# Two attention phases: another order of the score units and row units, transposes and second value stretch one step later

## What was changed

Score units are issued in the order 2, 1, 4, 3, 0, 5, row units in the order 4, 5, 2, 3, 0, 1. The transposes and the second value stretch move from behind step 3 to behind step 4. All engines follow the same order, and the counts they wait for are computed from positions in place of unit numbers. The steps of a group, with columns per head:

| step | before: scores, rows | after: scores, rows |
|---|---|---|
| 0 | u0 512, u3 512 | u2 384+128, u3 512 |
| 1 | u1 512, u4 384+128; first stretch | u1 512, u0 512; first stretch |
| 2 | u2 384+128, u5 384+128 | u4 256, u1 256 |
| 3 | u3 384+128, u0 512; transposes, second stretch | u3 384+128, u4 384+128 |
| 4 | u4 256, u1 256 | u0 512, u5 384+128; transposes, second stretch |
| 5 | u5 256, u2 256 | u5 256, u2 256 |

```diff
--- before.py
+++ after.py
@@ -672,27 +672,30 @@
 UNITS = 6
 PTW = 1280
 PT_AT = [0, 512, 1024, 896]
-PV_TURNS = [(1, 0, 256), (3, 256, 512)]
+SCORE_ORDER = [2, 1, 4, 3, 0, 5]
+ROW_SEQ = [4, 5, 2, 3, 0, 1]
+PV_TURNS = [(1, 0, 256), (4, 256, 512)]
 LEAD = 9
-MAXT_AT = 3
-PV_NEEDS = [max(u for u in range(UNITS) for kb, _ in KEYS[u // 2] if kb * P < q1) + 1 for _, q0, q1 in PV_TURNS]
+MAXT_AT = 4
+SCORE_POS = {u: i for i, u in enumerate(SCORE_ORDER)}
+PV_NEEDS = [max(SCORE_POS[u] for u in range(UNITS) for kb, _ in KEYS[u // 2] if kb * P < q1) + 1 for _, q0, q1 in PV_TURNS]
 
 
 def row_unit(n):
 
-    return [(n // UNITS, n % UNITS)] if n < UNITS * NGRP else []
-
-
-SCORE_AT, ROW_AT, UNIT_AT = {}, {}, {}
+    return [(n // UNITS, ROW_SEQ[n % UNITS])] if n < UNITS * NGRP else []
+
+
+SCORE_AT, ROW_AT = {}, {}
 for _n in range(LEAD):
     for _i in range(2):
-        ROW_AT[_n // UNITS, _n % UNITS, _i] = len(ROW_AT)
+        ROW_AT[_n // UNITS, ROW_SEQ[_n % UNITS], _i] = len(ROW_AT)
     if _n == UNITS - 1:
         ROW_AT[0, UNITS, 0] = len(ROW_AT)
 for _G in range(NGRP):
     for _k in range(UNITS):
         for _i in range(2):
-            SCORE_AT[_G, _k, _i] = len(SCORE_AT)
+            SCORE_AT[_G, SCORE_ORDER[_k], _i] = len(SCORE_AT)
             for _H, _u in row_unit(LEAD + UNITS * _G + _k):
                 ROW_AT[_H, _u, _i] = len(ROW_AT)
         if _k == MAXT_AT and _G + 1 < NGRP:
@@ -753,7 +756,7 @@
                 if part == 0:
                     if SCORE_AT[G, u, i] >= 4:
                         pe.wait_ge(x_ok, SCORE_AT[G, u, i] - 3)
-                    if u == 0 and i == 0:
+                    if u == SCORE_ORDER[0] and i == 0:
                         pe.wait_ge(row_ok, ROW_AT[G, UNITS, 0] + 1)
                 kb, o = KEYS[u // 2][part]
                 o -= SPAN[u // 2][0]
@@ -768,7 +771,7 @@
                 if part == 0:
                     if ROW_AT[G, u, i] >= 4:
                         pe.wait_ge(row_ok, ROW_AT[G, u, i] - 3)
-                    if streamed and u == 0 and i == 0 and gq == 0:
+                    if streamed and u == ROW_SEQ[0] and i == 0 and gq == 0:
                         pe.wait_ge(g.heads_ld[b], 16 * (5 if b else 6))
                 t, o = ROWS[u][part]
                 w = (t + 1) * P
@@ -778,7 +781,7 @@
                     mm.then_inc(row_ps, 1)
 
             def maxT(G):
-                pe.wait_ge(row_ok, max(ROW_AT[G, UNITS, 0] - 3, ROW_AT[G, UNITS - 1, 1] + 1))
+                pe.wait_ge(row_ok, max(ROW_AT[G, UNITS, 0] - 3, ROW_AT[G, ROW_SEQ[-1], 1] + 1))
                 for t in range(4):
                     last = nc.tensor.transpose(ps[:, row_bank(G, UNITS, 0), t * P:(t + 1) * P], mx[:, G % 2, t, :], g.idf[:, :])
                 last.then_inc(row_ps, 1)
@@ -814,7 +817,7 @@
                     maxT(0)
             for G in range(NGRP):
                 for k in range(UNITS):
-                    step([(G, k)], row_unit(LEAD + UNITS * G + k))
+                    step([(G, SCORE_ORDER[k])], row_unit(LEAD + UNITS * G + k))
                     if k == MAXT_AT and G + 1 < NGRP:
                         maxT(G + 1)
                     for x, turn in enumerate(PV_TURNS):
@@ -847,8 +850,8 @@
             for n, (G, u, i) in enumerate(SCORE_AT):
                 b, gq = G // HG, G % HG
                 if u < UNITS:
-                    act.wait_ge(e_ps, 2 * UNITS * G + 2 * u + i + 1)
-                    if u == 0 and i == 0 and G >= 2:
+                    act.wait_ge(e_ps, 2 * UNITS * G + 2 * SCORE_POS[u] + i + 1)
+                    if u == SCORE_ORDER[0] and i == 0 and G >= 2:
                         act.wait_ge(pv_ok, len(PV_TURNS) * (G - 1))
                     o, w = SPAN[u // 2]
                     nc.scalar.activation(PT[:, G % 2, 2 * (u % 2) + i, o:o + w], ps[:, e_bank(G, u, i), 0:w], ACT.Exp, scale=SCALE).then_inc(x_ok, 1)
@@ -860,7 +863,7 @@
         @block.gpsimd
         def _(pool):
             for G in range(NGRP):
-                for u in range(UNITS):
+                for u in SCORE_ORDER:
                     for part, (kb, o) in enumerate(KEYS[u // 2]):
                         if part == 0:
                             pool.wait_ge(x_ok, SCORE_AT[G, u, 1] + 1)
```

## What the kernel has to compute

```
layer 0: q, k, v = x@Wq, l2norm(x@Wk), x@Wv; rope(q), rope(k)
         v = kernel_regression(k, v, beta) in chunks of 64; k = k*beta
layer 1: q = x@w[:D].T, one k and one v for all 16 heads
both:    scores = einsum(q, k) * 0.25; causal mask
         attn = softmax(scores); out = (attn @ v) @ Wo
then layer norm, a feed-forward part (layer 0: dense, layer 1: 8 experts,
         the best one is taken), layer norm
```

## Baseline

| | |
|---|---|
| median of three runs | 1048.63 us |
| profiled execution | 1044.79 us (span 1043.1 us) |
| TensorE busy (matmuls) | 862.9 us, 83% |
| VectorE busy | 605.0 us, 58% |
| ScalarE busy | 459.4 us, 44% |
| GpSimd busy | 288.2 us, 28% |

### Profiler output for the unedited kernel

One profiled execution on the slowest core, in us unless ns is written; L12 is line 12 of the kernel. 1 busy time (PEld: TensorE's weight loads), 2 busy tenths in 40 slices (PEclk: granted clock), 3 DMA queues, 4 the chain that ended last, 5 costly groups with the idle time before them and its releaser, 6 DMA issues. The chain is left out here.

```text
span 1043.1 us, 22638 instructions
## 1 busy us (share of the span) xinstructions
PE 862.9 (83%) x8503; PEld 611.2 (59%) x8503; DVE 605.0 (58%) x2052; ACT 459.4 (44%) x1082; POOL 288.2 (28%) x538
## 2 busy tenths in 40 slices
PE   6874914899968999998999889969889999987884
PEld 3542913777746666657886345534466666576462
DVE  1874695465547878746343634450278878475264
ACT  2573511000003666663232876463246766655054
POOL 0770311355532333330001300000023333340635
PEclk9996556655557999999788999878879999998788
DMA  5055453513210263002000000000000000092461
GB/s 124 1 116 115 123 176 119 108 38 81 55 37 2 50 177 63 2 2 91 1 1 23 6 0 1 1 0 1 1 1 2 2 3 2 2 237 84 173 255 49
DMA packets 54437, 60.48 MB, mean 58 GB/s; under 512 B 9050, under 2 KB 40248, under 8 KB 54073
## 3 DMA queue, kind: packets, MB, share of 16 engines
q1 hardware_dynamic: 43976, 44.31, 15.8%
q10 hardware_dynamic: 7488, 6.85, 2.5%
q0 software_dynamic: 2864, 7.89, 2.2%
HBM read 29.75 MB, written 25.99 MB: 53 GB/s over the span
## 5 line engine op out<-in xcount | busy, mean ns | idle before, releaser
L837 DVE CUSTOM_DVE_ANT_0 l_masked_scores<-psum,mask_q_rows 128x128 bf16<-128x128 f32 (+3 forms) x512 | 220.0, 488 | 60.2 <-PE psum L776 60.2
L854 ACT ACTIVATE l_probs<-psum 128x512 f32<-128x512 f32 (+1 forms) x384 | 171.7, 530 | 75.9 <-PE psum L762 75.8
L868 POOL TENSOR_SCALAR_AFFINE_SELECT l_probs<-l_probs 128x256 f32<-128x256 f32 x256 | 101.5, 409 | 358.1 <-ACT l_probs L854 352.8
L776 PE MATMUL psum<-kb_heads,q_heads 32*128 32x384 f32 (+3 forms) x512 | 93.5, 488 | 10.4 <-DVE l_neg_max_rows L828 8.7
L776 PE MATMUL psum<-l_k_heads,l_q_heads 32*128 32x384 f32 (+3 forms) x512 | 93.8, 492 | 4.4 <-DVE l_neg_max_rows L828 2.7
L762 PE MATMUL psum<-l_q_and_max,l_k_heads 32*128 32x384 f32 (+3 forms) x512 | 91.6, 462 | 0.0
L762 PE MATMUL psum<-l_q_and_max,kb_heads 32*128 32x384 f32 (+3 forms) x512 | 90.9, 457 | 0.0
L796 PE MATMUL psum<-l_probs,rows_32k 128*32 128x256 f32 (+1 forms) x1536 | 82.5, 347 | 1.1 <-POOL l_probs L868 1.1
L776 PEld LDWEIGHTS psum<-kb_heads,q_heads 32*128 32x128 f32 x512 | 58.9, 197 | 18.0 <-DVE l_neg_max_rows L828 8.9
L641 POOL TENSOR_TENSOR v_new_and_ones<-v_and_k_rows 32x128 f32<-32x128 f32 x128 | 54.9, 446 | 49.1 <-DVE v_and_k_rows L618 45.5
L776 PEld LDWEIGHTS psum<-l_k_heads,l_q_heads 32*128 32x128 f32 x512 | 59.5, 198 | 12.0 <-DVE l_neg_max_rows L837 3.9
(11 more groups left out here) (351 smaller groups left out, 1684.7 us busy)
## 6 DMA issues: line engine op xcount, KB each, us to landing
sorted_scratch<-l1p_zeros SPq DMA_DIRECT2D x23, 257.0 KB, 7.1
gram_scratch<-rows_32k SPq DMA_DIRECT2D x4, 1024.0 KB, 5.2
rows_32k<-v_new_and_ones SPq DMA_DIRECT2D x64, 64.0 KB, 2.6
x_rows<-in_L_attn_x_dram SPq DMA_DIRECT2D x16, 128.0 KB, 6.7
heads_scratch<-rows_32k SPq DMA_DIRECT2D x2, 1024.0 KB, 5.4
heads_scratch<-q_kb_T SPq DMA_DIRECT2D x2, 1024.0 KB, 6.0
inverse_scratch<-block_inv SPq DMA_DIRECT2D x2, 1024.0 KB, 4.0
q_heads<-heads_scratch SPq DMA_DIRECT2D x2, 1024.0 KB, 7.0
```

The source lines that it names most:

```text
L776: mm = nc.tensor.matmul(ps[:, row_bank(G, u, i), o:o + w], QT(b, gq)[r, t * P:(t + 1) * P], KT(b, gq)[r, 0:w], start=True, stop=True)
L837: last = nc.vector.tensor_tensor_reduce(out=junk[:, n % 4, o:o + w], in0=ps[:, row_bank(G, u, i), o:o + w], in1=g.maskq[:, N - w:N], scale ...
L854: nc.scalar.activation(PT[:, G % 2, 2 * (u % 2) + i, o:o + w], ps[:, e_bank(G, u, i), 0:w], ACT.Exp, scale=SCALE).then_inc(x_ok, 1)
L868: last = nc.gpsimd.affine_select(out=d, in_=d, pattern=[[0, 2], [1, P]], compare_op=ALU.is_ge, fill=0.0, base=0, channel_multiplier=-1)
```

## A guess before measuring

TensorE was taken to bound the kernel where the change acts; 0.71 plus up to 0.31, less 0.1 to 0.3 us, gave about 0.75 us per group, 23 us over some 31 groups: 1025.5 us, between 1016 and 1040.

## Timing with the edit

New time over old: 0.9759, so faster.

| | before | after |
|---|---|---|
| median | 1047.43 us (1042.82 to 1048.93, 4 runs) | 1020.97 us (1014.7 to 1023.45, 4 runs) |
| ratio | | 0.9759, 95% interval 0.9719 to 0.9799 |
| span of the profiled execution | 1043.1 us | 1021.7 us |
| first row matmul to last result copy, layer 0 | 164.6 us | 152.8 us |
| the same, layer 1 | 165.1 us | 153.4 us |

The last rows are worked out from the first start of the row matmuls and the last start of the result copies in each phase. The two attention phases lost 23.5 us; the rest took 2.1 us longer. Each such sum comes from one profiled execution.

The account below looks back on a forecast made before the run.

Parts of the forecast that it names:

- The wait at the transposes: Transposes of the maxima waiting for VectorE, 0.71 us per group; issuing the last row unit sooner should make it all but vanish.
- The ScalarE gap: A weight load of the scores waiting for ScalarE, 0.31 us per group; said to be mostly removed.
- the units just ahead of the transposes: VectorE's reads would no longer have two 512-column units and two of 384+128 in unbroken succession ahead of the transposes' bank.
- The pairing is unchanged: Clause on TensorE: matmul work and the pairing of the quarters of the array stay as before; no size given.
- The cover behind the transposes: TensorE's transposes, values and one short step, about 3.0 us, cover VectorE's 2.75 us, so next scores barely wait.
- the other side: Short cover makes scores wait about 1 us per group for the query tile: 1058 us; chance of slower 0.08.
- The sum: Per group, 0.71 plus up to 0.31, less 0.1 to 0.3, gives about 0.75 us; over some 31 groups 23 us.
- new waits: Small waits the new order might add, set at 0.1 to 0.3 us per group against the gain.

## Afterwards

### Why the prediction was right, and where its reasons fell short

The forecast was 1025.5 us, between 1016 and 1040; the kernel took 1020.97 us. **The main cause:** the new orders and placement together keep VectorE from holding TensorE back. The evidence is a pair of kernels in which VectorE read only 128 columns of each block and left the rest out of the maximum. In a steady group (from the third interval between query and maximum tiles to the last but one of a phase, 24 in all) that took 0.69 us off the kernel before (9.27 to 8.58) and 0.03 us off the kernel after (8.35 to 8.32). So of the 0.92 us that a steady group lost by the change, 0.66 are VectorE's. At the start of a phase VectorE costs about as much as before: the lead-in (the row matmuls ahead of the first such tile) and the first two intervals, of both phases together, took 10.3 us less with the short reads in the kernel before and 10.7 us less in the kernel after, 1.3 us of that where the granted clock fell in one execution and not in the other. Over both attention phases the short reads gave 27.5 us before (329.7 to 302.2) and 10.2 us after (306.2 to 296.0); the difference, 17.3 us of the 23.5 us that the phases lost, is VectorE's. The other 6.2 us, 0.26 us in a steady group, remain with VectorE relieved. By the traces two waits of the kernel before go with them, the one for ScalarE (0.31 us) and 0.18 us that the transposes wait even with short reads; that was read and not tested.

**The wait at the transposes, 0.71 us per group, goes.** Right: it is absent from the trace after, and 0.66 us of VectorE's hold went with it. But where that hold shows is no guide to whether it is gone. With the new orders and the old placement the wait was gone as well, and the kernel took 1059.52 us, 1.35% more than before. With the new placement and the old orders it fell to 0.33 us at the weight load, and the kernel gained 0.28%, while short reads still took 0.57 us off its steady group (9.04 to 8.47). VectorE has some 7.6 us of work per group (27.21 busy of 30 us at 8.35 us per group), and with its idle time behind TensorE, 1.79 us per group before and 0.67 after, that makes about 9.4 us before and 8.2 after, against 9.27 and 8.35 measured. This is an account of its time and not a proof of what holds it.

**The ScalarE gap, 0.31 us per group, is mostly removed.** Right: no score load waits any more at the first 512-column step behind the long value stretch (step 0 of a group). A line of 0.20 us for ScalarE is left in the waits, but it stands behind the first value stretch, where the kernel before had 0.20 us too.

**Why VectorE idles less.** This step was missing in the forecast, which spoke of the units just ahead of the transposes. TensorE's matmuls come in bursts between two value stretches (the matmuls by the values, two runs of them per group), and the readers of scores and rows get nothing new in a stretch. Before, the bursts were 1536 and 1024 columns per head, and four PSUM banks rotate on each side; after, both are 1280 and begin with a 256-column step, so that VectorE has something to read sooner: its first read begins 0.77 us after the start of a 256-column step (812.23 to 813.00 in the kernel after) but 1.28 us after that of a 512-column one (800.65 to 801.93 with both orders new and the old placement). The longest idle time of VectorE behind TensorE fell from 1.2 to 0.5 us. Moving the first stretch by one step made the bursts 1536 and 1024 again and cost 9.6 us in the phases; moving the second one back made them 1792 and 768 and cost 44.2 us. Equal bursts with the short step last in one of them (the new placement with the old orders) took 324.8 us, 18.6 more than the kernel after. Bursts are not the whole of it: the kernel before, with bursts of 1536 and 1024 columns too, takes 9.27 us per steady group and the one with the first stretch moved 8.74, and moving the transposes alone cost 0.37 us with the bursts as they are after the change.

**The pairing is unchanged.** Right, and it carried more weight than one clause suggests. With the new row order and placement but scores in the old order, 512 columns lie beside 256 in two steps of a group, and the kernel took 1042.89 us, no gain at all. With VectorE relieved the mispaired order cost 17.1 us over the matched one, 0.53 us per group (0.57 in steady groups), about one short step (0.54 us). The Trainium skill, "TensorE: Matmul & The Clock Gate", section "Part 3: Packing small matmuls — row/col tiling", describes matmuls on different row groups of the array running side by side. The trace agrees: score and row matmuls of 256 columns start at 812.23, 812.23, 812.24 and 812.25 us and last 0.48 us each.

**The cover behind the transposes.** The forecast was that 3.0 us of TensorE work cover 2.75 us of VectorE's, so the next scores would barely wait. Right: the tile is finished at 812.51 and the scores of the next group start at about 812.77; a wait for it shows once per phase, 0.7 us. The danger named as the other side is real, though: with the second stretch moved back, one short step was the only cover, the scores waited 0.69 us a group, and that kernel took 1065.57 us.

**The sum.** 0.71 us of one wait and up to 0.31 of the other, less 0.1 to 0.3 for new waits, gave 0.75 us per group and over 31 groups 23 us. A steady group lost 0.92 us (0.66 by VectorE, 0.26 besides), so the new waits cost less than was set aside. The largest, 0.76 us of the first value stretch for GpSimd's mask, lay under matmuls still running; a kernel in which it was gone, with that stretch one step later and the bursts uneven, was slower. But only 24 groups are steady: they gave 22.1 us. The first two intervals of the phases took 5.0 us more than before (44.4 against 39.3 us), 1.3 of them in one interval in which TensorE's granted clock was down at 0.50 (1.2 GHz) for some 3.4 us (an estimate from the clocks of 0.85, 0.50 and 0.80 in three stretches of 2 us). The last intervals took 3.7 us less, lead-in and drain 2.8 us less. Together the phases lost 23.5 us and the medians 26.5 us. That 23 us came out so near is thus partly luck: a larger gain per group in fewer groups.

**Left open.** Moving the transposes alone back by one step cost 8.9 us in the phases, with equal bursts and no wait of theirs in the trace. The loss lies in the steps around them (3.63 us in place of 3.25), perhaps in one more change between whole-array and quarter-array matmuls; that was not tested. What takes the 0.26 us per group besides VectorE was not separated, nor why VectorE costs the start of a phase as much as before. No order tried beat the kernel after; one with other matched pairs (the same columns on both sides of each step) nearly tied with it (306.6 against 306.2 us).

### What to carry to other kernels

When one engine fills a few rotating banks in bursts and others empty them, try equal bursts that each start with a short unit; here they were the fastest. A wait that shows at one instruction inside the burst can go and the readers' hold stay, so test its going by the time and not by the wait. Reorder both sides of a paired stream together: here a pair cost about as much as its longer side. To weigh a reader, shorten its reads and compare one steady group, and the start of the phase apart from it, since TensorE's busy share reads full for a fast and a slow order alike.

### What the runs showed of the hardware

The busy share of TensorE told nothing here: 20.00 of 20 us in kernels whose group takes 8.35 us and 9.05 us (scores in the old order), both at a granted clock of 1.00. The 0.70 us between them show as no idle time of TensorE. The granted clock was 0.50 from at most 4 us into the lead-in to its end, in both phases of both kernels, and in one phase of the kernel after it fell there again for about 3.4 us, where the interval took 9.68 us in place of 8.35.
